# Feed-forward weights loaded in six pieces over two units, and identity transposes on TensorE in the four gaps of the end

## The chip, the cores and the metric

One Trainium2 chip, all 8 of its cores, which work on their own without talking to each other. The metric is device time in microseconds (us) of one execution, which is that of the slowest core. Engines: PE is TensorE (PEld its weight loads), DVE is VectorE, ACT is ScalarE, POOL is GpSimd, and SP is SyncE, which here only issues DMAs. TensorE's clock has two granted levels in these profiles, 2.4 GHz (1.00) and 1.2 GHz (0.50).

## The reference, cut to what matters

```python
x = _attn(_ln(x, g1, b1), _ln(x, g1, b1), Wq1, Wk1, Wv1, Wo1, bo1) + x   # self-attention, 2048 keys
x = _attn(_ln(x, g2, b2), context, Wq2, Wk2, Wv2, Wo2, bo2) + x          # context, 1601 keys
x = _geglu_ff(_ln(x, g3, b3), Wp, bp, Wf, bf) + x

def _geglu_ff(x, Wp, bp, Wf, bf):
    h = x @ Wp + bp
    a, gate = jnp.split(h, 2, axis=-1)
    return a * jax.nn.gelu(gate, approximate=False) @ Wf + bf
```

x has 2048 tokens of 256 numbers, all in float32; attention has 16 heads of 64. Wp is 256 x 2048 (2 MB) and Wf is 1024 x 256 (1 MB).

## The kernel before

Each core owns 256 of the 2048 tokens as queries and computes the keys and values of all tokens itself. The work goes by **units**: a unit is a pair of heads, units 0 to 7 are the first layer (16 tiles of 128 keys each), units 8 to 15 the second (13 tiles, the last with 65 keys). In a unit TensorE makes per tile the transposed scores (`scores`, L800 and L806), ScalarE takes their exponential (L1020), GpSimd adds up the sums (L773), and TensorE multiplies with the values (`weighted_values`, L820). Into these tiles are laced the jobs that get the next units ready: queries `q`, keys in four chunks `k0` to `k3`, maxima `m0` to `m7`, values `v`, and for the unit just done the sum (`sum`) and the output projection (`y`). Precise products are made of a high and a low part, so a weight is split into `hi` (a copy on ScalarE) and `lo` (a subtraction on VectorE).

The order is written out by hand. `PLACES[u]` has one line of words for each tile of unit u; a word is a job, done by each engine in its own queue at that place. `BETWEEN` has the same for the stretches ahead of unit 0, between the layers, and for the **end** between unit 15 and the feed-forward. SP walks through the same table and does the words that are DMAs:

- a word `kN` also stands for two copies within SBUF to `k_one` (L696), which a unit's scores need from their second matmul on;
- `row` is a copy of the row of maxima into `q_lo` (L703, 2 KB), which the same matmul needs; it is issued late in the unit ahead;
- `lk`, `qk`, `wk`, `wo`, `wv` load or split the small weights of later units (`lk` on SP waits until all four key chunks of the next unit are projected);
- `lff` stands once, in unit 12, and loads Wp into a half of `v_sb` and Wf into `ctx_stage` (L729, L730).

All of these DMAs leave through SP's one queue. The matmul that waits for `k_one` and `q_lo` is the second of a unit's first tile:

```python
if t == 0 and a == 0:
    pe.wait_ge(keys_copied, 32 * K_CHUNKS * (u + 1))
    pe.wait_ge(rows_placed, 16 * (u + 1))
```

The words `ff0` to `ff11` of units 14 and 15 split the loaded feed-forward weights.

The end has four jobs in TensorE's order: the last sum, `yt.0` and `yt.1` (output projection of the two query tiles, L932), `lt.2.0` and `lt.2.1` (transposes of the two normalised tiles, L938). Between them VectorE and ScalarE make reciprocals, add, take the mean and variance, and normalise. Then the feed-forward: 8 steps f of 12 matmuls for gate and up (L994), and for each f 6 matmuls down (L975), two steps behind.

Of the kernel before, what the change touches and what calls it, by code (L numbers as in the profile page):

```python
# [11 lines left out]
P = 128  # L12
# [6 lines left out]
FF = 1024  # L19
# [176 lines left out]
for _u in (9,):  # L196
# [12 lines left out]
        "pv wk wo",  # L209
        "y qk wv",  # L210
    )
for _u in (10, 11, 13,):
    PLACES[_u] = (
        "k0 q",
        "lk",
        "m0 k1 pv",
        "m1 k2 k3",
        "m2",
        "pv",
        "m3 pv m4",  # L220
        "qk v0 m5",
        "v1 v2 m6",
        "m7",
        "sum wk pv v3 row",
        "pv",
        "y wo wv",
    )
for _u in (12,):
    PLACES[_u] = (
        "k0 q",  # L230
        "lk",
        "m0 k1 pv lff",
        "m1 k2 k3",
        "m2",
        "pv",
        "m3 pv m4",
        "qk v0 m5",
        "v1 v2 m6",
        "m7",
        "sum wk pv v3 row",  # L240
        "pv",
        "y wo wv",
    )
# [63 lines left out]
def unit_jobs(u):  # L307

    layer, T = layer_of(u), u + 1
    S = LAYERS[layer].steps  # L310
    ahead = T < UNITS
    within = ahead and layer_of(T) == layer
    values = [("v", Q, n) for Q, n in VALUES.get(u, ())]
    wv = WEIGHTS.get(u)

    def jobs_of(word):
        kind, n = word.rstrip("0123456789"), word.lstrip("abcdefghijklmnopqrstuvwxyz")
        n = int(n) if n else 0
        if kind == "q":
            return [("q", T)] if within else []  # L320
        if kind == "k":
            return [("k", T, n)] if ahead else []
        if kind == "m":
            return [max_job(T, n)] if within else []
        if kind == "row":
            return [("row", T)] if within else []
        if kind == "v":
            return values[n:n + 1]
        if kind in ("sum", "y"):
            return [(kind, u - 1)] if u not in (0, PAIRS) else []  # L330
        if kind == "ctx":
            return [("ctx", 2 * u - 2 + n)] if 1 <= u <= 4 else []
        if kind == "wk":
            return [("wk", u + 2)] if u + 2 < UNITS else []
        if kind == "wv":
            return [("wv", wv), ("load_wv", wv + 1)] if wv is not None else []
        if kind == "qk":
            return [("load_q", u + 3)] if u + 3 < UNITS else []
        if kind == "lk":
            return [("load_k", u + 2)] if u + 2 < UNITS else []  # L340
        if kind == "wo":
            return [("load_wo", T)] if u > 0 and T < UNITS else []
        if kind == "lb":
            return [("load_bias", n)]
        if kind == "lff":
            return [("load_ff",)]
        if kind == "ff":
            return [("ff", n)]
        if kind in ("pv", "exp"):
            return [(kind,)]  # L350
        raise ValueError(word)

    return [[job for word in line.split() for job in jobs_of(word)] for line in PLACES[u]]


# [117 lines left out]
def xattn_block(nc, x, ctx, cols, bias, wqk, wv, wo, wp, wf, out):  # L473
# [4 lines left out]
    with stack:  # L478
# [156 lines left out]
        def taken(job):  # L635
            return work_taken[bank_of[job]]
# [17 lines left out]
        def _(sp):  # L654
# [34 lines left out]
            for step in STEPS:  # L689
                for job in step.jobs:  # L690
                    if job[0] == "k":
                        _, T, j = job
                        start, width = LAYERS[layer_of(T)].key_chunks[j]
                        sp.wait_ge(hi_ready, COUNTS.split[job] + 1)
                        for a in range(2):
                            sp.dma_start(k_one[T % 2][a][0:HALF, start:start + width].bitcast(FP32),  # L696
                                         k_both[T % 2][a][a * HALF:(a + 1) * HALF, start:start + width].bitcast(FP32)
                                         ).then_inc(keys_copied, 16)
                    elif job[0] == "row":
                        T = job[1]  # L700

                        sp.wait_ge(taken(job), uses[job])
                        sp.dma_start(q_lo[T % 2][HALF:HALF + 1, :, :].bitcast(FP32),  # L703
                                     max_rows[:, :].bitcast(FP32)).then_inc(rows_placed, 16)
                    elif job[0] == "load_q":

                        sp.wait_ge(work_ready, number["q", job[1] - 2] + 1)
                        load_q(job[1])
                    elif job[0] == "load_k":

                        sp.wait_ge(work_ready, number["k", job[1] - 1, K_CHUNKS - 1] + 1)
                        load_k(job[1])
                    elif job[0] == "load_wv" and job[1] < QUARTERS:

                        sp.wait_ge(wv_ready, job[1])
                        load_wv(job[1])
                    elif job[0] == "load_bias":
                        sp.wait_ge(bias_added, job[1])
                        load_bias(job[1])
                    elif job[0] == "load_wo":  # L720
                        sp.wait_ge(work_ready, number[last_y(job[1] - 2)] + 1)
                        load_wo(job[1])
                    elif job[0] == "load_ff":


                        sp.wait_ge(values_used, FIRST_TILE[PAIRS + 2 * PER_QUARTER])
                        for k in range(2 * CTX_GROUPS):
                            sp.wait_ge(taken(("ctx", k)), uses["ctx", k])
                        sp.dma_start(w_p_raw, wp.rearrange("p c n -> p (c n)")).then_inc(up_loaded, 16)  # L729
                        sp.dma_start(w_f_raw, wf.rearrange("p f n -> p (f n)")).then_inc(down_loaded, 16)  # L730
            for j in range(Q_TILES):
                sp.wait_ge(result_ready, j + 1)
                sp.dma_start(out_dram[:, j, :], x_own[:, j, :]).then_inc(out_stored, 16)
# [43 lines left out]
        def _(pe):  # L777
# [48 lines left out]
            def max_pair(job):  # L826
# [6 lines left out]
                for a in range(2):  # L833
                    n = COUNTS.max_number[job] + a
                    if n >= 3:
# [2 lines left out]
                                     k_both[T % 2][a][:, start:start + width],  # L838
                                     start=True, stop=True).then_inc(max_ready, 1)

            def work_job(job, unit_tiles):
                kind, work = job[0], work_of(job)

                if uses[job] > 1:
                    pe.wait_ge(taken(job), uses[job] - 1)
# [117 lines left out]
                    behind.append(step.tile)  # L963


            pe.wait_ge(ff_weights_ready, FF_PIECES)
            pe.wait_ge(ff_input_hi, Q_TILES)
            pe.wait_ge(out_copied, UNITS)
# [34 lines left out]
        def _(act):  # L1003
# [19 lines left out]
            def job_part(job):  # L1023
# [13 lines left out]
                if kind == "ff":  # L1037
                    k = job[1]
                    if k == 0:

                        act.wait_ge(up_loaded, 16)
                        act.wait_ge(values_used, FIRST_TILE[UNITS - PER_QUARTER])
                    if k == UP_PIECES:

                        act.wait_ge(down_loaded, 16)
                        act.wait_ge(scores_ready, FIRST_TILE[UNITS - 1])
                    raw, hi, _ = ff_piece(k)
                    nc.scalar.copy(hi, raw).then_inc(ff_hi_ready, 1)
                    return
# [321 lines left out]
```

## Time and profile before

| what | value |
|---|---|
| runs of the kernel before | 561.02 us median of 3 (560.24 to 562.35) |
| the profiled execution | 559.93 us |
| its span on the slowest core, 4 | 557.5 us (the eight cores: 553.5 to 557.5 us) |
| busy share of PE, DVE, ACT, POOL on core 4 | 94%, 68%, 53%, 52% |
| chain of work that ended last, by engine | PE 85%, DVE 8%, DMA 3%, the rest under 2% each |

The span runs from a core's first to its last instruction; the time of an execution has some 2.4 us more. The profile gives the granted clock in slices, and a trace per core from which waits, DMA issues and single stretches can be read.

### The profile page before, as it was taken

The page shows a single profiled execution, that of the slowest core. Times are in us where ns is not written, and L with a number is a line of the kernel's source. Part 1 is how long each engine was busy: PE and PEld are TensorE (multiplying, and loading weights), DVE is VectorE, ACT ScalarE, POOL GpSimd, SP SyncE. Part 2 cuts the span into 40 slices and gives each one's busy share as a digit, 9 for nine tenths or more (in the row PEclk, how much of TensorE's full clock was granted, in tenths as well). Part 3 has the DMA queues.
Part 4 walks back from the last instruction along what each step waited for, and adds up shares of the span by engine and source line. Part 5 has one row for each costly group of instructions (what it writes and reads, how often), then busy time and mean ns, then how long its engine had stood idle before and what let it go on. Part 6 is the DMA issues. An engine that isn't in the chain of part 4 may idle for free.

```text
span 557.5 us, 9657 instructions; the slowest of 8 cores (553.5 to 557.5 us)
## 1 busy us (share of the span) xinstructions
PE 525.4 (94%) x3550; PEld 422.1 (76%) x3550; DVE 377.9 (68%) x672; ACT 297.8 (53%) x577; POOL 291.2 (52%) x228
## 2 busy tenths in 40 slices
PE   1699999999999999999999999999999979999877
PEld 1588777878778787787677888778778867776567
DVE  5895747767477674767935457488766746788864
ACT  2456555464554645637364745656464636565631
POOL 5431565736457365573975005675756553777600
PEclk9999999999999999999999999999999988999969
DMA  7623304031040310303121002121221371120000
GB/s 193 179 52 73 75 1 96 1 81 43 11 96 1 85 39 22 85 11 77 37 55 34 29 20 69 31 70 36 63 64 35 101 214 44 36 60 11 0 2 20
DMA packets 21980, 31.40 MB, mean 56 GB/s; under 512 B 3373, under 2 KB 15918, under 8 KB 21678
## 3 DMA queue, kind: packets, MB, share of 16 engines
q1 hardware_dynamic: 21934, 30.79, 21.4%
q8 instruction: 29, 0.48, 0.3%
q14 instruction: 17, 0.14, 0.1%
HBM read 15.53 MB, written 0.26 MB: 28 GB/s over the span
## 4 chain that ended last, share of the span: by engine, by line
PE 85%; DVE 8%; DMA 3%; ACT 1%; issue 1%; SPq 1%; DVEq 0%; ACTq 0%
PE attn_out L820 18%; PE work L874 13%; PE scores L800 11%; PE work L888 11%; PE max_scores L837 9%; PE scores L806 9%; DVE part_max L1165 3%; DMA k_one<-k_both 2%; PE work L900 2%; PE work L926 2%; PE scores L888 2%; PE max_scores L994 2%; PE work L918 1%; DMA v_sb<-x 1%; PE scores L975 1%; DVE v_sb L1146 1%
## 5 line engine op out<-in xcount | busy, mean ns | idle before, releaser
L773 POOL TENSOR_TENSOR sums<-sums,probs 128x512 f32<-128x512 f32 (+1 forms) x194 | 252.4, 1301 | 102.6 <-ACT probs L1020 93.7
L1020 ACT ACTIVATE probs<-scores 128x512 f32<-128x512 f32 (+1 forms) x232 | 133.6, 598 | 94.8 <-PE scores L806 77.8
L1165 DVE TENSOR_REDUCE part_max<-max_scores 128x1 f32<-128x512 f32 (+2 forms) x256 | 147.0, 627 | 28.8 <-PE max_scores L837 26.9
L800 PE MATMUL scores<-q_hi,k_both 128*128 128x256 f32 (+1 forms) x464 | 129.4, 302 | 0.4 <-ACT probs L1020 0.4
L806 PE MATMUL scores<-q_lo,k_one 65*128 65x256 f32 (+1 forms) x464 | 120.9, 284 | 3.3 <-DMA k_one<-k_both 3.3
L1222 DVE TENSOR_TENSOR k_both<-work,k_both 64x512 fp32r<-64x512 f32 (+2 forms) x122 | 76.6, 628 | 56.6 <-ACT k_both L1074 55.2
L800 PEld LDWEIGHTS scores<-q_hi,k_both 128*128 128x128 f32 (+1 forms) x464 | 87.2, 188 | 24.7 <-issue 19.4
L820 PE MATMUL attn_out<-probs,v_sb 128*64 128x256 f32 x824 | 104.1, 387 | 0.0
L806 PEld LDWEIGHTS scores<-q_lo,k_one 65*128 65x128 f32 (+1 forms) x464 | 87.5, 189 | 5.8 <-DMA k_one<-k_both 3.6
L1074 ACT CAST k_both<-work 64x512 fp32r<-64x512 f32 (+2 forms) x122 | 64.9, 532 | 31.4 <-PE work L874 30.1
L773 POOL TENSOR_TENSOR sums<-probs 128x512 f32<-128x512 f32 x16 | 20.6, 1285 | 114.2 <-ACT probs L1020 110.6
L837 PE MATMUL max_scores<-k_both,q_hi 128*128 128x512 f32 (+2 forms) x256 | 79.3, 387 | 1.0 <-DVE part_max L1165 0.4
L820 PEld LDWEIGHTS attn_out<-probs,v_sb 128*64 128x64 f32 x824 | 53.6, 136 | 34.4 <-issue 8.1
L1086 ACT COPY v_sb<-work 128x512 f32<-128x512 f32 (+1 forms) x44 | 25.1, 572 | 47.3 <-PE work L888 47.1
L837 PEld LDWEIGHTS max_scores<-k_both,q_hi 128*128 128x128 f32 x256 | 42.1, 189 | 10.8 <-issue 4.5
L888 PE MATMUL work<-w_v_parts,xn_hi 128*128 128x256 f32 x232 | 43.2, 288 | 0.0
L888 PEld LDWEIGHTS work<-w_v_parts,xn_hi 128*128 128x128 f32 x232 | 35.0, 189 | 3.5 <-issue 1.9
L1222 DVE TENSOR_TENSOR q_lo<-work,q_hi 64x256 fp32r<-64x256 f32 x28 | 11.8, 421 | 28.0 <-ACT q_hi L1079 27.8
L1227 DVE RECIPROCAL sum_recip<-work 128x256 f32<-128x256 f32 x14 | 24.5, 1753 | 3.6 <-PE work L918 3.6
L1257 DVE TENSOR_TENSOR x_own<-x_own,work 128x512 f32<-128x512 f32 x14 | 9.6, 686 | 21.7 <-PE work L926 21.7
L888 PE MATMUL work<-w_v_parts,xn_lo 128*128 128x256 f32 x116 | 23.3, 282 | 0.0
L1079 ACT CAST q_hi<-work 64x256 fp32r<-64x256 f32 x56 | 20.6, 367 | 3.2 <-PE work L900 2.6
(160 smaller groups left out, 703.9 us busy)
## 6 DMA issues: line engine op xcount, KB each, us to landing
k_one<-k_both SPq DMA_DIRECT2D x64, 128.0 KB, 2.3
k_one<-k_both SPq DMA_DIRECT2D x48, 100.0 KB, 2.2
v_sb<-x SPq DMA_DIRECT2D x4, 512.0 KB, 6.6
w_v<-wv SPq DMA_DIRECT2D x8, 256.0 KB, 2.6
w_q<-wqk SPq DMA_DIRECT2D x16, 128.0 KB, 2.3
w_k_raw<-wqk SPq DMA_DIRECT2D x16, 128.0 KB, 2.3
w_o<-wo SPq DMA_DIRECT2D x16, 128.0 KB, 2.0
v_sb<-wp SPq DMA_DIRECT2D x1, 2048.0 KB, 10.3
```

Source lines behind the costliest of these rows:

```text
L773: nc.gpsimd.tensor_tensor(acc, probs[0:rows, (g - 1) % RING, :] if t == 1 else acc, probs[0:rows, g % RING, :], ALU.add).then_inc(sums_add ...
L800: nc.tensor.matmul(dst, k_both[b][a][:, cut], q_hi[b][a][:, :], start=True, stop=False)
L806: last = nc.tensor.matmul(dst, k_one[b][a][:, cut], q_lo[b][:, a, :], start=False, stop=True)
L820: last = nc.tensor.matmul(out_bank[a * HALF:(a + 1) * HALF, 0:QUERIES], values_of(Q)[0:m, t, col:col + HALF], probs[0:m, g % RING, a * QUE ...
L837: nc.tensor.matmul(max_banks[n % 3][:, 0:width], q_hi[T % 2][a][:, i * P:(i + 1) * P], k_both[T % 2][a][:, start:start + width], start=Tru ...
L874: last = nc.tensor.matmul(work[:, 0:width], (w_k_hi, w_k_lo)[part // 2][0:rows, part % 2, :], src[0:rows, start:start + width], start=(n = ...
L888: last = nc.tensor.matmul(work[0:m, (t % 2) * QUARTER:(t % 2 + 1) * QUARTER], src[0:rows, t * P:t * P + m], w_v_parts[Q % 2][0:rows, part, :],
L1020: nc.scalar.activation(probs[0:m, g % RING, :], score_banks[g % 2][0:m, :], ACT.Exp, scale=SCALE).then_inc(probs_ready, 1)
L1074: last = nc.scalar.copy(k_both[T % 2][a][rows, start:start + width], work[rows, 0:width])
L1086: nc.scalar.copy(values_of(Q)[0:m, 2 * n:2 * n + tiles, :], work[0:m, 0:tiles * QUARTER].rearrange("p (t n) -> p t n", n=QUARTER)).then_in ...
L1165: nc.vector.tensor_reduce(part_max[:, a * Q_TILES + i, j:j + 1], max_banks[n % 3][:, 0:width], AX.X, ALU.max).then_inc(max_taken, 1)
L1222: last = nc.vector.tensor_tensor(lo, work_of(job)[rows, 0:width], hi.bitcast(FP32), ALU.subtract)
```

## The change

Three edits. First, `lff` becomes six words: `lff0` to `lff3` load a quarter of Wp each (512 KB), in unit 12, and `lff4` and `lff5` half of Wf each (512 KB), in unit 13. Units 12 and 13 get tables of their own for that; all other words stay where they were. Second, the waits of the splits count the pieces (64 for four, 32 for two). Third, `keep_clock(n)` issues n transposes of the identity into the bank `max_scores0`, which nothing reads until the feed-forward starts it anew; 15 stand ahead of `yt.0`, 14 ahead of `lt.2.0`, 9 ahead of `lt.2.1`, and 20 ahead of the feed-forward. They wait for nothing and signal nothing.

```diff
-for _u in (10, 11, 13,):
+for _u in (10, 11,):
...
     PLACES[_u] = (
         "k0 q",
         "lk",
-        "m0 k1 pv lff",
+        "m0 k1 pv",
         "m1 k2 k3",
         "m2",
-        "pv",
-        "m3 pv m4",
+        "pv lff0",
+        "m3 pv m4 lff1",
+        "qk v0 m5",
+        "v1 v2 m6",
+        "m7",
+        "sum wk pv v3 row",
+        "pv lff2",
+        "y wo wv lff3",
+    )
+for _u in (13,):
+    PLACES[_u] = (
+        "k0 q",
+        "lk",
+        "m0 k1 pv",
+        "m1 k2 k3",
+        "m2",
+        "pv lff4",
+        "m3 pv m4 lff5",
...
-                        sp.wait_ge(values_used, FIRST_TILE[PAIRS + 2 * PER_QUARTER])
-                        for k in range(2 * CTX_GROUPS):
-                            sp.wait_ge(taken(("ctx", k)), uses["ctx", k])
-                        sp.dma_start(w_p_raw, wp.rearrange("p c n -> p (c n)")).then_inc(up_loaded, 16)
-                        sp.dma_start(w_f_raw, wf.rearrange("p f n -> p (f n)")).then_inc(down_loaded, 16)
+                        n = job[1]
+                        if n == 0:
+                            sp.wait_ge(values_used, FIRST_TILE[PAIRS + 2 * PER_QUARTER])
+                            for k in range(2 * CTX_GROUPS):
+                                sp.wait_ge(taken(("ctx", k)), uses["ctx", k])
+                        piece = slice(n % 4 * FF, (n % 4 + 1) * FF)
+                        if n < 4:
+                            sp.dma_start(w_p_raw[:, piece],
+                                         wp.rearrange("p c n -> p (c n)")[:, piece]).then_inc(up_loaded, 16)
+                        else:
+                            sp.dma_start(w_f_raw[:, piece],
+                                         wf.rearrange("p f n -> p (f n)")[:, piece]).then_inc(down_loaded, 16)
...
+            def keep_clock(transposes):
+
+
+                for _ in range(transposes):
+                    nc.tensor.transpose(max_banks[0][:, 0:P], ident[:, :], ident[:, :])
+
             def work_job(job, unit_tiles):
                 kind, work = job[0], work_of(job)
+                if job == ("yt", UNITS - 1, 0):
+                    keep_clock(15)
+                elif job == ("lt", 2, 0):
+                    keep_clock(14)
+                elif job == ("lt", 2, 1):
+                    keep_clock(9)
...
+            keep_clock(20)
             pe.wait_ge(ff_weights_ready, FF_PIECES)
...
-                        act.wait_ge(up_loaded, 16)
+                        act.wait_ge(up_loaded, 64)
...
-                        act.wait_ge(down_loaded, 16)
+                        act.wait_ge(down_loaded, 32)
```

What SP issues in unit 12 and early in unit 13, before (each row a DMA, destination and source, with its shape; `x2` stands for two alike in a row):

```order
L696 DMA k_one<-k_both 64x400 x2
L659 DMA w_k_raw<-wqk 128x256
L696 DMA k_one<-k_both 64x400 x2
L729 DMA v_sb<-wp 128x4096
L730 DMA ctx_stage<-wf 128x2048
L696 DMA k_one<-k_both 64x400 x2
L696 DMA k_one<-k_both 64x402 x2
L656 DMA w_q<-wqk 128x256
L703 DMA q_lo<-max_rows 1x4x128
L668 DMA w_o<-wo 128x256
L696 DMA k_one<-k_both 64x400 x2
```

And the same stretch of SP's order after the change, on to the row of unit 14:

```order
L712 DMA k_one<-k_both 64x400 x4
L712 DMA k_one<-k_both 64x402 x2
L749 DMA v_sb<-wp 128x1024 x2
L672 DMA w_q<-wqk 128x256
L719 DMA q_lo<-max_rows 1x4x128
L749 DMA v_sb<-wp 128x1024
L684 DMA w_o<-wo 128x256
L749 DMA v_sb<-wp 128x1024
...
L712 DMA k_one<-k_both 64x402 x2
L752 DMA ctx_stage<-wf 128x1024 x2
L719 DMA q_lo<-max_rows 1x4x128
```

The two large loads stood ahead of four `k_one` copies and of the row of unit 13; now all copies of unit 12 go first, then half of Wp, then the row, then the other half; Wf goes ahead of the row of unit 14.

What TensorE does at the end before, from the last values to the feed-forward (destination bank and operands; the number after a name is a buffer):

```order
L820 MATMUL attn_out<-probs,v_sb 64x256 x12
L918 MATMUL scores0<-probs,ones 64x256 x6
L918 MATMUL scores0<-sums,ones 64x256 x2
L932 MATMUL scores1<-w_o1,o_norm 128x256
L932 MATMUL work1<-w_o1,o_norm 128x256
L938 MATMUL work0<-ident,probs 128x128 x2
L938 MATMUL scores0<-ident,probs 128x128 x2
L994 MATMUL max_scores0<-ctx_hi,xn_hi 128x256 x2
```

And after the change:

```order
L953 MATMUL scores0<-sums,ones 64x256 x2
L868 MATMUL max_scores0<-ident 128x128 x15
L967 MATMUL scores1<-w_o1,o_norm 128x256
L967 MATMUL work1<-w_o1,o_norm 128x256
L868 MATMUL max_scores0<-ident 128x128 x14
L973 MATMUL work0<-ident,probs 128x128 x2
L868 MATMUL max_scores0<-ident 128x128 x9
L973 MATMUL scores0<-ident,probs 128x128 x2
L868 MATMUL max_scores0<-ident 128x128 x20
L1030 MATMUL max_scores0<-ctx_hi,xn_hi 128x256 x2
```

58 transposes have come in, in front of four instructions that wait for VectorE; nothing else on TensorE moved.

## Rows read from the trace of the kernel before

**Rows 1.** The page: TensorE's granted clock in 40 equal slices, in tenths.

```profile
PEclk9999999999999999999999999999999988999969
```

**Rows 2.** The view of cores: spans and mean granted clock.

```profile
core 0: 555.8 us, clock 0.988
...
core 4: 557.5 us, clock 0.985
...
core 6: 557.4 us, clock 0.988
```

**Rows 3.** TensorE's waits, 440 to 475 us, core 4, then core 6: total, times, longest.

```profile
PE scores L806 <- DMA k_one<-k_both: 3.3, 1, 3.3
...
PE scores L806 <- DMA k_one<-k_both: 2.6, 1, 2.6
```

**Rows 4.** SP's timeline on core 4: start, duration, line, DMA.

```profile
427.41 0.64 SPq L703 DMA_DIRECT2D q_lo<-max_rows  x1
...
441.09 0.33 SPq L729 DMA_DIRECT2D v_sb<-wp  x1
441.47 0.43 SPq L730 DMA_DIRECT2D ctx_stage<-wf  x1
...
452.52 0.65 SPq L703 DMA_DIRECT2D q_lo<-max_rows  x1
...
482.12 0.64 SPq L703 DMA_DIRECT2D q_lo<-max_rows  x1
```

**Rows 5.** SP's timeline on core 6, the same two rows of maxima.

```profile
453.46 0.65 SPq L703 DMA_DIRECT2D q_lo<-max_rows  x1
...
481.25 0.64 SPq L703 DMA_DIRECT2D q_lo<-max_rows  x1
```

**Rows 6.** DMA issues on core 4: size, median us from issue to landing.

```profile
v_sb<-wp SPq DMA_DIRECT2D x1, 2048.0 KB, 10.3
```

**Rows 7.** Stretches on core 4: length, busy time (instructions) by engine, then granted clock.

```profile
458.18:463.81 5.63, 5.63 (x18) 4.23 (x20) 1.14 (x2) 2.75 (x7) 0.00 (x0) 0.50 0.10 23
...
535.59:538.90 3.31, 3.31 (x15) 3.31 (x16) 0.96 (x3) 0.70 (x3) 0.00 (x0) 0.50 0.02 5
538.90:554.30 15.40, 15.40 (x130) 15.26 (x129) 9.32 (x24) 3.33 (x7) 0.00 (x0) 1.00 0.00 1
```

**Rows 8.** TensorE's timeline at the end, core 4: start, length, [idle before <- releaser].

```profile
525.74 0.60 PE L918 MATMUL scores<-sums,ones 128*64 128x256 f32 x4
527.93 0.67 PE L932 MATMUL scores<-w_o,o_norm 128*128 128x256 f32 x2 [1.59 <-DVE o_norm L1245]
528.96 1.19 PE L932 MATMUL work<-w_o,o_norm 128*128 128x256 f32 x2 [0.37 <-issue]
531.28 0.66 PE L938 MATMUL work<-ident,probs 128*128 128x128 f32 x2 [1.13 <-DVE probs L1297]
532.81 0.66 PE L938 MATMUL scores<-ident,probs 128*128 128x128 f32 x2 [0.87 <-DVE probs L1297]
535.59 0.77 PE L994 MATMUL max_scores<-ctx_hi,xn_hi 128*128 128x256 f32 x2 [2.12 <-DVE xq_t L1194]
```

**Rows 9.** A stretch of core 6's feed-forward, as in rows 7.

```profile
534.44:540.28 5.84, 5.83 (x27) 5.84 (x28) 2.20 (x6) 1.19 (x4) 0.00 (x0) 0.50 0.01 3
```

**Rows 10.** TensorE's timeline on core 6: the transpose `lt.2.0`.

```profile
530.14 0.66 PE L938 MATMUL work<-ident,probs 128*128 128x128 f32 x2 [1.36 <-DVE probs L1297]
```

**Rows 11.** TensorE's timeline early on core 4: eight transposes.

```profile
25.73 1.04 PE L852 MATMUL work<-ident,v_sb 128*128 128x128 f32 x8
```

**Rows 12.** TensorE's timeline at the start, core 0.

```profile
18.11 2.05 PE L900 MATMUL scores<-xq_t,w_q 128*128 128x256 f32 x4 [3.12 <-DVE xn_hi L1273]
19.95 1.91 PE L852 MATMUL work<-ident,v_sb 128*128 128x128 f32 x8
21.52 0.91 PE L874 MATMUL scores<-xn_hi,w_k_hi 128*128 128x512 f32 x2
22.27 0.63 PE L874 MATMUL scores<-xn_lo,w_k_hi 128*128 128x512 f32 x2
```

More of the change, by code:

```diff
@@ L345, in jobs_of @@
         if kind == "lff":
-            return [("load_ff",)]
+            return [("load_ff", n)]
         if kind == "ff":
```

## The prediction

> **What bounds the kernel now.** TensorE is busy nearly all the time (the table above), so I first read the page's row of its granted clock [rows 1]: full nearly everywhere, with two dips, in slices 33 and 34 (446 to 474 us) and from slice 37 on (the end). Both dips are places where TensorE had stopped before. Then the view of cores [rows 2], because the slowest core is the time: core 4 has 557.5 us and core 6 has 557.4; the others lie at 555.8 or less. So a gain counts only so far as both of these get it.
>
> The first dip: from 440 to 475 us TensorE waits once, for a copy to `k_one`, 3.3 us on core 4 and 2.6 on core 6 [rows 3]. SP's timeline shows what stands ahead of that copy: the two loads of the feed-forward weights, 3 MB, issued at 441.09 and 441.47, before the last copies and before the row of maxima at 452.52 [rows 4]. The 2 MB alone took 10.3 us to land [rows 6], some 200 KB a microsecond; 3 MB at that pace, with the copies behind, end at about 457 to 458, so that the row issued at 452.52 and the last copies sat in the queue for some 4 us. The distance of the rows of maxima measures a unit: 25.11 us for unit 12 (427.41 to 452.52), 29.60 for unit 13 (452.52 to 482.12). After the wait the clock stands at 0.50 up to 463.81, with 5.63 us of TensorE work in that stretch [rows 7].
>
> The second dip: after the last sum TensorE waits for VectorE four times, 1.59, 1.13, 0.87 and 2.12 us, with a short 0.37 between [rows 8], and the feed-forward begins at half speed. On core 4 that lasts 3.31 us of it [rows 7], on core 6 5.84 us [rows 9]. After it TensorE is busy without a gap to the last product.
>
> **The change part by part: the loads.** All key copies of unit 12 now go ahead of the weights; then 1 MB, then the row, then 1 MB; the last 1 MB goes after the key copies of unit 13. What was late (copies and row of unit 13) has at most 1 MB ahead of it. At 200 KB a microsecond that is 5.2 us; issued about 443.5 (SP was through with the four remaining copies by then or shortly after), it lands by 450, and the row is issued at 452.52. So I take the wait as gone. The splits that need the weights come in units 14 and 15, for each piece at least a unit (23 us) after its issue, so their larger counts cost nothing; without that cover they would hold ScalarE's queue, and with it the exponentials.
>
> What is unit 13 worth without the wait? It has fewer value products than unit 12: one tile's 5 instead of four tiles' 20, 15 fewer at 0.118 us (15.40 us for 130 at full clock [rows 7]), so 25.11 - 1.77 = 23.3. Core 6 as a check: its unit took 27.79 us [rows 5]; less the 2.6 of wait that is 25.2, and what is left over is of the size of a shorter dip. I take 23.4. Gain: core 4 29.60 - 23.4 = **6.2 us** (3.3 wait, and half of the 5.63 us at half speed, 2.8, which agrees), core 6 27.79 - 23.4 = **4.4 us**. Bounds: the wait alone (3.3 and 2.6) if the slow clock cost nothing else, and 0.6 more than I take if some of the other small waits of unit 13 go too.
>
> **The transposes.** Their price: eight transposes of the same shape at full clock took 1.04 us [rows 11]; less the tail of the last one that is about 0.11 each. At half speed eight took 1.91 [rows 12], 0.22 each. At full clock 15, 14, 9 and 20 of them take 1.65, 1.54, 0.99 and 2.2 us. The gaps are 1.59, then (core 6, whose `yt` ran at full clock) 1.36 [rows 10], 0.87 and 2.12 [rows 8]. So each batch is as long as its gap, and overruns by 0.06, 0.18, 0.12 and 0.08; a batch starts before the instruction ahead has drained, so I take 0.2 us of cost together (0 to 0.44). VectorE and ScalarE have nothing to do with them.
>
> What they may give: a full clock through the end. Then `yt.1` takes 0.67 as `yt.0` did and not 1.19 (core 4 only); of these 0.52 VectorE passes on perhaps 0.3, as it is busy with the mean and variance at that time (0 to 0.52). The last `lt` pair, at 0.66, loses about 0.28. The feed-forward gains half of its slow stretch: 1.65 on core 4, 2.92 on core 6. Taken back: at full clock step f=2 has to wait for the product of f=0 with just f=1's 12 matmuls (1.42 us) in between, where all later steps have 18 (2.13) and show no wait; 0.15 (0 to 0.4). Sum: core 4 0.3 + 0.28 + 1.65 - 0.2 - 0.15 = **1.9 us**, core 6 0.28 + 2.92 - 0.2 - 0.15 = **2.85 us**.
>
> Do transposes hold the clock? No stretch of before has transposes alone. The nearest is core 0's start [rows 12]: after 3.12 idle us TensorE does 2.05 us of matmuls and 1.91 us of transposes, all at half speed, and within the next pair of matmuls the clock rises (the pair takes 0.91, the next one 0.63). So a stretch of work of which nearly half was transposes raised the clock. I read it as: they count, at least in part. The Trainium skill, page "TensorE: Matmul & The Clock Gate", section "Part 4: PE-mode transpose", says otherwise: the full clock does not engage for transposes, since they are not counted as busy in the way matmuls are. By that rule the end would go as the third rival below has it, 559.6 us instead of this sum. Core 0's rise speaks against the rule, but not for transposes alone, so that rival keeps a chance.
>
> **The sum.** Core 4: 557.5 - 6.2 - 1.9 = 549.4. Core 6: 557.4 - 4.4 - 2.85 = 550.15, now the slowest; core 0 starts from 555.8, and the other cores have such a wait and such an end too. The span falls by 7.35 us, and the profiled execution's 559.93 becomes 552.6. The median of the three runs was 1.1 above the profiled one; part of that spread comes from the wait that goes, so I add half: **553.1 us**, 1.4% faster. A measurement of this kernel can tell about 0.5% from no change, 2.8 us.
>
> **The rivals.**
>
> *Held, but not on every core.* Gaps of about 0.4 us stay open behind `yt.0` and `lt.2.0`, and eight cores must all stay up. If the clock falls once on the core that then is slowest, up to the 2.9 us return: 554.6 to 556.5.
>
> *The loads still make a row late.* Wf is issued after unit 13's last key copies and has to land before the row of unit 14, which comes some 1.8 us earlier in its unit than unit 13's did. By 200 KB a microsecond 1 MB has about a microsecond to spare. If it is late, unit 14 begins 0.5 to 1.5 us late, and a dip of the clock as in unit 13 (core 6's 25.2 - 23.4 = 1.8, core 4's 2.8) may come with it: 555 to 557.5. At 557.5 the loads have given back nothing on core 6.
>
> *Transposes don't hold the clock, which falls when it did.* Then 14, 9 and 20 of them run at 0.22: 3.1, 2.0 and 4.4 us in gaps of 1.13, 0.87 and 2.12, so core 4's feed-forward starts up to 5.4 us later and is still slow at first: 557.5 - 6.2 + 5.4 = 556.7, and 559.6 for the median by the same reckoning. Against it speaks the rise on core 0 [rows 12]. The Trainium skill's page "TensorE: Matmul & The Clock Gate", section "Part 4: PE-mode transpose", would have it so.
>
> *Slower: transposes don't hold the clock, and it falls as soon as they begin.* All 58 at 0.22 are 12.8 us in 6.1 us of gaps, each before an instruction that VectorE's answer has long released, so everything behind them is 6.7 us late. Core 6: 557.4 - 4.4 + 6.7 = 559.7, so 562.6: slower than before, and by over 0.5% as soon as the loads give core 6 less than 3.2 us. Against it: on core 4 the clock fell only after `yt.0`, though TensorE did nothing in the gap before (`yt.0` took 0.67, `yt.1` 1.19 [rows 8]).
>
> **How the numbers follow.** Chances: the forecast 0.66 (551 to 554.5), held on some cores only 0.12, a late row 0.08, not held 0.09, not held from the first 0.05. The range takes the first three, with 0.6 more gain in unit 13, no overrun and no addition for the median at its low end: 550.8 to 557.5; the likeliest one's own is 551 to 554.5. Faster by over 0.5%: 0.86, the first three. The third rival lies within 0.5%, the last one on the border: same 0.11, slower 0.03.
>
> **What would show it.** Unit 13 should take 23 to 24 us on every core, with no wait for `k_one` at its start and the clock full; the row of unit 14 should come in time. At the end the granted clock should stay at 1.00 from the last sum to the last product on every core; the batches should take 1.65, 1.54, 1.0 and 2.2 us; the feed-forward should begin about 8.9 us after the last sum (9.25 - 0.3 - 0.28 + 0.2 on core 4) and run for about 17.3 (144 products at 0.118, the wait of f=2 and a tail). The prediction is wrong if transposes of 0.22 us stand in the gaps, if the dip in unit 13 stays on any core, or if it moves to the start of unit 14.

## The result and the profile after

In the same session the changed kernel took 553.52 us (median of 4 runs, 553.37 to 553.65) and the kernel before 560.63 us (median of 4, 559.76 to 562.35): a ratio of 0.9869 (95% interval 0.9845 to 0.9894), 1.3% faster. In a later session the ratio was 0.9879 (0.9863 to 0.9896). No median or ratio here counts three executions of these sessions, two of the kernel before (607.54 and 622.74 us) and one of a variant (610.79 us), in which all four cores of one die had a mean granted clock of 0.81 to 0.86.

The page's row of the granted clock, which had two dips [rows 1], has neither left; the 8 in its last slice is a level of core 4 that comes below:

```profile
PEclk9999999999999999999999999999999999999998
```

The view of cores after: span and mean granted clock.

```profile
core 4: 551.2 us, clock 0.995
core 5: 550.5 us, clock 0.995
core 6: 548.5 us, clock 1.000
```

Six cores have 0.999 or 1.000 (548.5 to 550.2 us), cores 4 and 5 do not; that remainder comes below. Core 6, one of the two slowest before [rows 2], is now one of the two fastest.

**Unit 13.** SP's timeline on core 4 after; lines 749 and 752 are the pieces of Wp and Wf, line 719 the rows of maxima.

```profile
453.29 0.66 SPq L719 DMA_DIRECT2D q_lo<-max_rows  x1
453.99 0.43 SPq L749 DMA_DIRECT2D v_sb<-wp  x1
...
469.99 1.09 SPq L752 DMA_DIRECT2D ctx_stage<-wf  x2
476.72 0.65 SPq L719 DMA_DIRECT2D q_lo<-max_rows  x1
```

The rows of maxima are now 476.72 - 453.29 = 23.43 us apart, where they were 29.60 [rows 4]. From the first score of unit 13 to that of unit 14 all eight cores take 23.42 us, to the hundredth; before it was 25.87 to 29.58. The view of TensorE's waits is empty from 440 to 475 us on core 4, where a wait of 3.3 us for `k_one` stood [rows 3]. What ended that wait was the last of the four key copies behind the loads, and not the row of maxima: the chain of work that ended last, in the kernel before on core 4, goes through it (start, length), and by the trace's semaphore events the last key copy landed within 0.1 us of TensorE's start on all eight cores, 0.1 to 1.3 us behind the row.

```profile
445.13 13.00 DMA k_one<-k_both
458.18 0.58 PE scores L806
```

Such copies now take 2.2 us from issue to landing (core 4 after, 440 to 472 us):

```profile
k_one<-k_both SPq DMA_DIRECT2D x4, 100.5 KB, 2.2
```

The clock is full (stretches: length, busy time by engine, granted clock, DMA share, GB/s):

```profile
455.00:480.00 25.00, 25.00 (x170) 19.84 (x168) 18.31 (x33) 14.65 (x30) 16.85 (x14) 1.00 0.46 129
```

**The end.** TensorE's timeline on core 4 after; line 868 is the filler, and the other rows answer to [rows 8].

```profile
520.35 0.60 PE L953 MATMUL scores<-sums,ones 128*64 128x256 f32 x4
520.88 1.86 PE L868 MATMUL max_scores<-ident 128*128 128x128 f32 x15
522.57 0.63 PE L967 MATMUL scores<-w_o,o_norm 128*128 128x256 f32 x2
523.57 0.67 PE L967 MATMUL work<-w_o,o_norm 128*128 128x256 f32 x2 [0.37 <-issue]
524.08 1.69 PE L868 MATMUL max_scores<-ident 128*128 128x128 f32 x14
525.61 0.40 PE L973 MATMUL work<-ident,probs 128*128 128x128 f32 x2
525.85 1.15 PE L868 MATMUL max_scores<-ident 128*128 128x128 f32 x9
527.13 0.41 PE L973 MATMUL scores<-ident,probs 128*128 128x128 f32 x2
527.37 2.35 PE L868 MATMUL max_scores<-ident 128*128 128x128 f32 x20
529.50 0.48 PE L1030 MATMUL max_scores<-ctx_hi,xn_hi 128*128 128x256 f32 x2
```

The four long gaps are closed and nothing behind them is later. From the end of the last sum (520.95) to the start of the feed-forward (529.50) it is 8.55 us, and 8.55 to 8.57 on every core; before it was 8.80 to 9.25. The transposes start 0.11 us apart, the price at full clock. The feed-forward takes 17.8 us on six cores, where it took 19.0 to 20.2.

**Cores 4 and 5.** There it takes 18.9 and 18.8 us. A stretch of it on core 4, and about the same one on core 6, columns as above:

```profile
536.90:548.50 11.60, 11.51 (x86) 11.29 (x85) 5.97 (x17) 1.90 (x4) 0.00 (x0) 0.81 0.00 0
```

```profile
536.90:546.50 9.60, 8.81 (x73) 8.46 (x71) 5.57 (x14) 1.43 (x3) 0.00 (x0) 1.00 0.00 0
```

From 536.9 us on core 4 was granted 0.81, a level between the two seen before the change, and kept it to its last product. A product there starts 0.133 us behind the one ahead, and 0.118 at full clock. It costs 18.9 - 17.8 = 1.1 us, on the slowest core.

**Where the time came from**, by core. Core 6: unit 13 4.38 us, the end (31.88 - 29.16) 2.72, and 1.69 because its first score came that much earlier (46.88 us, 48.57 before): 8.79 of the 8.83 us by which its span fell. Core 4: unit 13 6.16, the end (31.17 - 30.23) 0.94, less 0.80 because its first score came later: 6.30 of 6.33. When the first score comes hangs on when a core's first inputs are normalised: the first turn began at 11.00 us (core 4) and 11.61 (core 6) before, at 11.94 and 10.41 after. That changes from execution to execution, and with it which core is the slowest.

### The profile page after: what moved, and what is told of

The parts are those of the page before. It is cut to its first block, busy times and chain, and to the rows that moved or that the text cites. A ratio compares the mean times of both kernels' runs of the same rounds, so it can differ in the third digit from the quotient of the medians.

```text
span 551.2 us, 9777 instructions; the slowest of 8 cores (548.5 to 551.2 us)
## 1 busy us (share of the span) xinstructions
PE 526.2 (95%) x3608; PEld 425.3 (77%) x3608; DVE 378.0 (69%) x672; ACT 297.5 (54%) x577; POOL 291.6 (53%) x228
## 4 chain that ended last, share of the span: by engine, by line
PE 89%; DVE 7%; DMA 1%; ACT 1%; issue 1%; SPq 0%; DVEq 0%; ACTq 0%
PE attn_out L843 19%; PE work L909 13%; PE work L923 11%; PE scores L823 11%; PE max_scores L860 10%; PE scores L829 9%; DVE part_max L1201 3%; PE work L961 2%; PE scores L923 2%; PE work L935 2%; PE max_scores L1030 2%; PE work L953 1%; DMA v_sb<-x 1%; PE max_scores L868 1%; PE scores L1011 1%; DVE v_sb L1182 1%
```

## The experiments

Two theories were to be told apart for each half. Loads: the wait is gone because the pieces now stand behind the key copies, and half of Wp behind the row of maxima too, which the loads had delayed (the place), or because no piece is over 512 KB (the size). End: transposes hold the clock as matrix products do, or the clock would have stayed for another reason. Line numbers in the rows are those of each variant.

### Each half alone

The loads alone:

```diff
-                    keep_clock(15)
+                    keep_clock(0)
```

and so for the other three. 

> The six pieces at their new places, without any of the 58 transposes. If the two halves of the change add up as in the prediction, unit 13 takes 23.4 us on every core without a wait, the end goes as before (feed-forward 8.8 to 9.25 us after the last sum, granted clock 0.50 for 7 to 10 us), and the time is 555.5 to 557 us, so about 0.8% under the kernel before. Rival: if the stall in unit 13 only shifted the clock's dip and the end owed part of its slow stretch to it, the end is better too and the time is near 554. If the third level of the clock (0.81, seen in the feed-forward of the changed kernel on two cores) comes from the transposes, it is absent here.

Measured: 555.1 us, ratio 0.9906 (0.9886 to 0.9925), a little under the range expected. Unit 13 takes 23.42 to 23.44 us on every core, and the end is that of before: 30.6 to 31.6 us, the feed-forward 8.80 to 8.95 after the last sum and 19.0 to 20.0 long. TensorE's timeline on core 6 shows the last gap as it was, and a product pair at 0.63 behind it where one takes 0.40 at full clock:

```profile
530.32 0.77 PE L1030 MATMUL max_scores<-ctx_hi,xn_hi 128*128 128x256 f32 x2 [2.12 <-DVE xq_t L1230]
530.88 0.63 PE L1030 MATMUL max_scores<-ctx_hi,xn_lo 128*128 128x256 f32 x2
```

The transposes alone, with both weights whole at their old place:

```diff
-        "m0 k1 pv",
+        "m0 k1 pv lff",
...
+                        sp.dma_start(w_p_raw, wp.rearrange("p c n -> p (c n)")).then_inc(up_loaded, 16)
+                        sp.dma_start(w_f_raw, wf.rearrange("p f n -> p (f n)")).then_inc(down_loaded, 16)
```

> The 58 transposes with both weights loaded whole at the old place. If the halves add up: the wait of 2 to 3.5 us and the dip of unit 13 stay (unit 13 26 to 30 us), the end stays at full clock with the feed-forward 8.6 us after the last sum, and the time is 557 to 558.5 us. Rival: if the end's clock was held by something else than the transposes (the smoother run-up through unit 13), the end is slow as before and the batches of 14, 9 and 20 run at 0.22 us each: 563 us or more.

Measured: 557.83 us (median of 5), ratio 0.9955 (0.9939 to 0.997). The end takes 29.16 to 29.2 us on all eight cores, at full clock; unit 13 takes 24.96 to 30.12, with this wait on core 5:

```profile
PE scores L824 <- DMA k_one<-k_both: 3.1, 1, 3.1
```

The halves give 0.94% and 0.45%, 1.39% together, and the whole change 1.31%: they add, within their intervals.

### The loads: place or size

Whole again (2 MB and 1 MB), but behind the row of unit 13; the transposes stay:

```diff
-        "pv lff0",
-        "m3 pv m4 lff1",
+        "pv",
+        "m3 pv m4",
...
-        "pv lff2",
-        "y wo wv lff3",
+        "pv lff",
+        "y wo wv",
...
-        "pv lff4",
-        "m3 pv m4 lff5",
+        "pv",
+        "m3 pv m4",
```

> The changed kernel with both weights loaded whole (2 MB and 1 MB, as before), but issued after the row of unit 13 instead of ahead of it; the transposes stay. If what cost was the order in SP's one queue, and not the size of a transfer, there is no wait in unit 13 (23.4 us) and none at unit 14, and the time is that of the changed kernel, 553.5 us within 0.5. Rival: if 3 MB in one go are too much in any place, the copies and the row of unit 14 come late in turn, a wait of 1 to 3 us stands at the start of unit 14 with a dip of the clock behind it, and the time is 556 to 559.

Measured: 553.11 us, ratio 0.9878 (0.9858 to 0.9898); unit 13 23.42 to 23.45 us and unit 14 24.15 to 24.17, no wait for a transfer, though 3 MB go out within a microsecond (SP's timeline, core 4):

```profile
452.62 0.64 SPq L719 DMA_DIRECT2D q_lo<-max_rows  x1
453.59 0.34 SPq L747 DMA_DIRECT2D v_sb<-wp  x1
453.99 0.42 SPq L748 DMA_DIRECT2D ctx_stage<-wf  x1
```

The two key copies issued behind them, from 457.30, take 10.5 us to land here, but unit 14 needs them only at 478 us.

The other way about, all six pieces at the old place and none at the new ones:

```diff
-        "m0 k1 pv",
+        "m0 k1 pv lff0 lff1 lff2 lff3 lff4 lff5",
...
```

> The changed kernel with all six pieces issued one behind the other at the old place, ahead of the last key copies of unit 12. If the order in the one queue is what cost, the wait at the start of unit 13 is back, 1.9 to 3.5 us, and unit 13 takes 25 to 30 us; the time is that of keep_only, 557 to 559 us. Rival: if pieces let the copies behind them through sooner than whole loads, the wait is well under 1.9 us.

Measured: 559.63 us in one execution; the wait is back, 4.6 us on core 4 and 2.1 to 4.7 by core (1.9 to 3.5 expected), and unit 13 takes 27.39 to 30.39 us. SP's timeline, TensorE's first wait, and two stretches of core 4, all of this variant:

```profile
441.93 2.34 SPq L749 DMA_DIRECT2D v_sb<-wp  x4
444.32 1.40 SPq L752 DMA_DIRECT2D ctx_stage<-wf  x2
...
453.36 0.65 SPq L719 DMA_DIRECT2D q_lo<-max_rows  x1
```

```profile
460.29 0.58 PE L829 MATMUL scores<-q_lo,k_one 65*128 65x256 f32 x1 [4.58 <-DMA k_one<-k_both]
```

```profile
453.00:457.00 4.00, 2.71 (x18) 1.80 (x16) 1.68 (x4) 1.46 (x3) 2.53 (x2) 1.00 1.03 243
457.00:461.00 4.00, 0.71 (x3) 0.71 (x4) 0.00 (x0) 0.00 (x0) 0.00 (x0) 0.64 0.48 101
```

The last columns are to be read here: the DMA engines are full (1.03) until past 457 us, and TensorE gets on at 460.29. The row was issued at 453.36 into that, but it was again a key copy that landed last, 0.5 us behind the row: the last of four, issued at 447.76. So the place decides and not the size; six pieces at the wrong place are no better than two.

How much may stand ahead of the row alone, behind all key copies? Four pieces, 2 MB:

```diff
-        "m3 pv m4 lff1",
+        "m3 pv m4 lff1 lff2 lff3",
...
-        "pv lff2",
+        "pv",
...
-        "y wo wv lff3",
+        "y wo wv",
```

> The changed kernel with all four pieces of Wp (2 MB, not 1 MB) ahead of the row of unit 13; the rest as it was. At the 200 KB a microsecond of the trace before, 2 MB issued at about 443.5 us end at about 454 to 455, so the row issued at 452.5 comes some 0.5 to 2 us late: a wait at the start of unit 13 of that length, with or without a dip of the clock, and unit 13 at 24 to 27 us. Rival: if the small copy does not have to wait for the pieces ahead of it, there is no wait and unit 13 takes 23.4 us.

Measured: 552.45 us in one execution, unit 13 23.41 to 23.44 us on every core, no wait. The expectation missed. SP's timeline and the stretches around the row on core 4 show why:

```profile
443.29 2.97 SPq L749 DMA_DIRECT2D v_sb<-wp  x4
...
452.13 0.66 SPq L719 DMA_DIRECT2D q_lo<-max_rows  x1
```

```profile
452.00:453.00 1.00, 1.00 (x9) 0.47 (x8) 0.77 (x3) 0.70 (x2) 0.00 (x0) 1.00 0.88 335
453.00:454.00 1.00, 1.00 (x8) 0.92 (x7) 0.00 (x0) 0.46 (x1) 0.93 (x1) 1.00 0.14 52
```

The DMA engines ran nearly empty at about 453, some 10 us after the first piece went out (443.29) and a microsecond after the row was issued. So the pace of 2 MB in 10.3 us [rows 6] was about right; I had put the end at 454 to 455, and a row issued into the last microsecond of the queue is not late at all: it landed 1.7 us after its issue, as in the variant with the whole loads behind it, where nothing stood ahead of it. All 3 MB between the key copies and the row were not tried.

### The end: what fills the gaps

Identity products in place of the transposes, half as many (8, 7, 5 and 10), each as long as two transposes:

```diff
-                    nc.tensor.transpose(max_banks[0][:, 0:P], ident[:, :], ident[:, :])
+                    nc.tensor.matmul(max_banks[0][:, 0:P], ident[:, :], ident[:, :], start=True, stop=True)
```

> The changed kernel with plain float32 products of the identity in the place of the transposes, 8, 7, 5 and 10 of them; one such product takes TensorE as long as two of the transposes, so the gaps are filled as far. If transposes count for the clock like products, nothing changes: clock full at the end, 553.5 us within 0.3. Rival: if transposes count for less and only just held it, products hold it no better, but the third level of 0.81 may come on more cores, since they use the array more: up to 1 us slower.

Measured: 552.88 us, ratio 0.9867 (0.9851 to 0.9883), the end 29.2 to 29.6 us at full clock on every core: the same as with transposes.

Fewer transposes, 8, 7, 4 and 10 for half, 4, 3, 2 and 5 for a quarter (the four counts alone are edited):

> The changed kernel with about half the transposes in each gap: 8, 7, 4 and 10. If a gap must be filled nearly whole to hold the clock, it falls on several cores and the end is 30 to 32 us long on these. If half is enough, the clock stays full on all cores and the end is 29.0 to 29.2 us, with the feed-forward 8.5 us after the last sum (no batch overruns its gap). I expect the clock to fall on some cores and not on others.

> The changed kernel with 4, 3, 2 and 5 transposes in the gaps of the end in place of 15, 14, 9 and 20. Half of them held the clock at 1.00 on every core, with 0.57 to 0.87 us left idle in each gap. With a quarter some 1.0 us of the first and third and 1.4 us of the last gap stay idle. If any interruption of the long gaps is enough: clock 1.00 to the end on every core, 552.5 to 553.2 us. If the idle time that stays counts: the clock falls on some or all cores as in the kernel before, feed-forward 18.5 to 20 us there, 553.5 to 555.2 us. The second is taken as likelier.

Measured, in one execution each: with half 552.89 us, clock 1.000 on all eight cores, the end 29.2 to 29.6. My first expectation missed: half is enough. With a quarter 554.72 us, and the clock falls on every core, 5.5 to 8.8 us after the last sum, for 3.4 to 6.8 us; the feed-forward takes 19.0 to 20.2 (on cores 4 and 5 with the level of 0.81 on top). TensorE's timeline behind the last batch, half (core 4), then a quarter (core 2), with what stayed idle in brackets:

```profile
529.64 0.47 PE L1030 MATMUL max_scores<-ctx_hi,xn_hi 128*128 128x256 f32 x2 [0.87 <-DVE xq_t L1230]
529.95 0.40 PE L1030 MATMUL max_scores<-ctx_hi,xn_lo 128*128 128x256 f32 x2
```

```profile
528.20 0.59 PE L1030 MATMUL max_scores<-ctx_hi,xn_hi 128*128 128x256 f32 x2 [1.41 <-DVE xq_t L1230]
528.59 0.63 PE L1030 MATMUL max_scores<-ctx_hi,xn_lo 128*128 128x256 f32 x2
```

The last batch alone (0, 0, 0, 20):

> The changed kernel with transposes in the last of the four gaps alone (20, ahead of the feed-forward). The clock then falls as it did before, during the yt and lt steps, so the 20 start at half speed. If transposes raise the clock as products do, they count as the first part of the climb: 20 at 0.22 us take up to 4.4 us in a gap of 2.1 to 2.6, the feed-forward begins 1.5 to 2.3 us later than in loads_only (10.4 to 11.1 us after the last sum), but less of it is slow, 0 to 3.5 us of it at 0.50; the end is 30 to 31.5 us long. Rival: if transposes only keep a clock from falling and cannot raise one, the feed-forward is slow for 3.3 to 6 us as in loads_only, and the end is 32.5 to 34 us long.

Measured: 555.25 us in one execution, no better than the loads alone. The clock falls 2.9 to 5.3 us after the last sum, before the 20 begin. TensorE's timeline on core 4 shows them at 0.22 us each, twice the gap that they were to fill:

```profile
527.93 4.47 PE L868 MATMUL max_scores<-ident 128*128 128x128 f32 x20
```

The feed-forward begins 10.27 to 10.77 us after the last sum in place of 8.80 to 8.95, and then takes 17.8 to 18.4 us in place of 19.0 to 20.0: the gain there is given back at its start. The third rival had put 4.4 us for these 20 at half clock. Filler held a clock that was up; once it was down, filler delayed.

### The 0.81, and a filled start

No profile of a variant on the second session's chip had the level of cores 4 and 5. So the changed kernel ran once more, unaltered, beside one with the same filler in gaps of the start.

> The changed kernel once more, unaltered, beside the next one. The question is the granted clock of 0.81 that cores 4 and 5 had in the feed-forward of its first profile, and that none of the variants with the same end had. If that level belongs to the chip or the session of that first run: no core below 1.00 between 26 us and the last 4 us, feed-forward 17.8 us on every core, and a median near that of the variants, 552.5 to 553.2 us. If it belongs to this kernel (its 58 transposes in front of the feed-forward): 0.81 again on one or more cores from about 5 us into the feed-forward, those cores 0.8 to 1.2 us longer than the others, median 553.3 to 553.8 us.

Measured: 553.23 us, ratio 0.9879, on a third session's chip. The profiled execution has no 0.81, and 552.80 us; in the other three, two to four cores show 0.994 or 0.995 as cores 4 and 5 did, always both of a pair (4 and 5, or 4 to 7), and they take 552.91, 553.54 and 554.15. The traces of those three were not kept, so that it is the same level is read from these means alone. Neither of the two expectations holds alone. By such means and the profiles, the level comes and goes between executions of one program: in all four of the first session, in three of four here, in the profile of the quarter-filled kernel (cores 4 and 5, from 537.5 us) and in that of the filled start below (6 and 7), and in none of the ten executions, on the second session's chip, of the four kernels with half or more of the end's gaps filled and no wait in unit 13 (products, whole loads behind the row, half, four ahead), where no core shows less than 0.997. What sets it was not found.

The start:

```diff
+                if job == ("turn", 0, 0):
+                    keep_clock(48)
+                elif job == ("turn", 1, 0):
+                    keep_clock(8)
+                elif job == ("q", 0):
+                    keep_clock(26)
```

> The changed kernel with the same transposes in three gaps of the start as well: 48 ahead of the first turn, which TensorE reaches 10 us before its input is there, 8 ahead of the third and 26 ahead of the first query projection (idle 1.04 and 3.12 us there). In the trace of the changed kernel the query projection, the turn behind it and the first key products run at half clock, from 19.2 to 24.6 us on core 4, 5 us of work. If filling holds the clock at the start as it does at the end, TensorE has 1.00 from before 19 us, that work takes about half, and the kernel gains what VectorE doesn't eat (VectorE has a stretch without a gap from 9.95 to 21.7 us there): 1 to 2.5 us, so 551 to 552.5 us. If the start is bound by VectorE and the transfers: 0 to 0.5 us. If the transposes stay at half clock in the start, the first batch ends about 13 us and pushes the first turn by 1 us: up to 1 us slower.

Measured: 553.0 us, ratio 0.9874 (0.9859 to 0.9889), the same as without. TensorE's timeline at the start, core 1, first of the changed kernel run again, then of the filled start:

```profile
10.51 1.94 PE L887 MATMUL work<-ident,v_sb 128*128 128x128 f32 x8 [10.51 <-DVE v_sb L1182]
...
17.73 2.05 PE L935 MATMUL scores<-xq_t,w_q 128*128 128x256 f32 x4 [3.12 <-DVE xn_hi L1309]
...
24.75 0.66 PE L887 MATMUL scores<-ident,v_sb 128*128 128x128 f32 x4 [0.91 <-DVE q_lo L1258]
...
28.56 0.62 PE L860 MATMUL max_scores<-k_both,q_hi 128*128 128x512 f32 x2
```

```profile
1.53 7.59 PE L868 MATMUL max_scores<-ident 128*128 128x128 f32 x48 [1.53 <-POOL ident L763]
10.09 1.09 PE L893 MATMUL work<-ident,v_sb 128*128 128x128 f32 x8 [0.96 <-DVE v_sb L1188]
...
17.39 1.10 PE L941 MATMUL scores<-xq_t,w_q 128*128 128x256 f32 x4 [0.74 <-DVE xn_hi L1315]
...
23.48 1.12 PE L893 MATMUL scores<-ident,v_sb 128*128 128x128 f32 x4 [2.71 <-DVE q_lo L1264]
24.39 1.92 PE L893 MATMUL work<-ident,v_sb 128*128 128x128 f32 x8
...
28.13 0.62 PE L860 MATMUL max_scores<-k_both,q_hi 128*128 128x512 f32 x2
```

Up to the first turn TensorE does nothing but 48 transposes, 0.21 us apart at first and 0.11 from some point between 4.3 and 7.3 us on, by core: transposes alone raised the clock, which rows 12 had left open. So it came up early (turn 1.09 for 1.94, projection 1.10 for 2.05), yet from the first turn to the last row it is 28.13 - 10.09 = 18.04 us, against 28.56 - 10.51 = 18.05. The work that became faster waits longer for VectorE's `q_lo`, 2.71 for 0.91, and behind that gap the clock falls (eight transposes 1.92, not 1.04). So one more batch, in that gap:

```diff
+                elif job == ("turn", 2, 1):
+                    keep_clock(22)
```

> The kernel with the filled start, with 22 transposes more in the one gap left there: TensorE stood idle 2.70 us for VectorE's q_lo, from 22.2 to 24.9 us on core 2, and the clock fell to 0.50 for 3.41 us right behind it, on seven of eight cores at about the same place. If that fall ate what the filled start had gained: no core below 1.00 between 8 us and the last 4 us, the 3.4 us of work behind the gap take half, and the kernel is 0.8 to 1.7 us below the filled start, 551.3 to 552.3 us. If VectorE sets the pace there in any case: the clock is held and the time is that of the filled start, 552.7 to 553.2 us.

Measured: 551.58 us (median of 5, 551.26 to 552.73), ratio 0.9847 (0.983 to 0.9863), the fastest of all. Core 1 again:

```profile
10.35 1.09 PE L895 MATMUL work<-ident,v_sb 128*128 128x128 f32 x8 [1.67 <-DVE v_sb L1190]
...
20.87 2.56 PE L868 MATMUL max_scores<-ident 128*128 128x128 f32 x22
23.75 0.66 PE L895 MATMUL scores<-ident,v_sb 128*128 128x128 f32 x4 [0.32 <-DVE q_lo L1266]
24.24 1.04 PE L895 MATMUL work<-ident,v_sb 128*128 128x128 f32 x8
...
27.21 0.62 PE L860 MATMUL max_scores<-k_both,q_hi 128*128 128x512 f32 x2
```

27.21 - 10.35 = 16.86 us: 1.2 less, all of it behind the gap. From the first turn to the first score of the attention all eight cores take 35.61 to 35.65 us. With the filled start alone it was 36.8 to 37.1 on seven cores, and 35.61 on core 0, the one whose clock did not fall behind that gap; in the changed kernel run again 36.5 to 37.9. The median is 1.65 below the changed kernel run again, but that was on another chip, and the two ratios' intervals just touch; by the traces the start gives 0.8 to 2.3 us by core, 1.2 on most. On cores 2, 3 and 6 the clock still fell once, at 11 to 13 us, about when the first turn began, and was up again at 14.5 to 16; these cores show no cost of it.

## Why the prediction was right, and where it was off

The forecast was 553.1 us, and 553.52 were measured: direction, size and both mechanisms hold, but that the two are within 0.4 us is in part luck, as single cores missed by more and in both directions. By its steps:

- **The wait for `k_one` goes and unit 13 takes 23.4 us.** Right: 23.42 on all eight cores, gains of 6.16 and 4.38 us on cores 4 and 6 where 6.2 and 4.4 were put. That it is the place and not the size is shown by the two variants of place and size. Copies and row were both late, as put, but the copies were later, and ended the wait.
- **At 200 KB a microsecond, 1 MB ahead of the row lands in time.** It did, though 1.5 us later than put: on core 4 it went out from 444.44 and was through at about 451.5, not by 450; the row was issued at 453.29. 2 MB ahead of the row cost nothing either. The rival of a late row of unit 14 did not come: unit 14 took 24.15 to 24.18 us on every core, as before.
- **Transposes hold the clock.** Right, on all eight cores, at 0.11 us each. The Trainium skill's page "TensorE: Matmul & The Clock Gate", section "Part 4: PE-mode transpose", has it that the full clock does not engage for transposes; here 58 of them, half as many, and products in their place all held the clock at 1.00, and 48 of them alone raised it at the start, so in this kernel the measurement decides against that rule.
- **Overrun 0.2 us.** None: the instruction behind each batch starts where it does on an undelayed core of before: 1.6, 4.66 and 6.18 us after the last sum. On core 4 0.29 of the 0.52 us of `yt.1` was passed on, as put (0.3). So the feed-forward began at 8.56 us and not 8.9.
- **The feed-forward runs for 17.3 us.** 17.8: mis-sized by 0.5. On core 6 the wait of f=2 is 0.15 as put, and the product behind it takes 0.10 more; two products of the last step down take 0.21 more, and the first pair 0.07. The remaining 0.1 I did not place. With the step above the end came to 2.72 us on core 6 for 2.85, two errors that nearly cancel.
- **Core 6 is the slowest, with 550.15 us of span.** This step failed. Core 6 had 548.5 us, since its first inputs came 1.2 us earlier than in the profiled execution of before; core 4 was slowest, with 551.2 against 549.4 put, 0.8 of it from a later start and 1.1 from the level of 0.81. I had treated a core's start as fixed, and it differs from execution to execution by up to 2 us. The maximum over eight cores moves less than a single core, which helped the total come out close.
- **A third level of the clock** was in none of my cases. It took 1.1 us on a slowest core. The profiled execution run again, which was without it, took 552.80 us.
- **Slips of reading and of sums that the forecast did not rest on.** The second low slice of the clock's row is 39, not 37. The terms named for the low end of the range give 551.8 and not 550.8, and 2.9 us returned give 556.0 at most and not 556.5. The third rival was worked out on core 4 alone; on core 6 the same overruns give about 561 us, not 559.6.

The chance of 0.12 for a clock that falls on some cores had its reason in the gaps left open. In the half-filled kernel 0.56 to 0.88 us of each gap stayed and the clock held; in the quarter-filled one, with 0.89 to 1.42, it fell.

## What to carry to other kernels

Where a big transfer shares a queue with small ones on the critical path, look for the small copies that it will stand ahead of and move it behind them; the one that hurts most is the last of them to land, here the key copies and not the row. Cutting the transfer up adds nothing if the place is right and saves nothing if it is wrong. Where TensorE stops several times in front of dense work, fill the gaps with transposes or products that nobody reads while the clock is still up, in all of the gaps ahead of the work and not in the last alone, and check each batch against its gap: half was enough here, a quarter was not. A core that runs sooner into its next wait can lose the gain to a fall of the clock there, until that gap is filled too.

## What was not expected of the hardware

A granted clock of 0.81 (0.8125 in the records) in the last 10 to 12 us of the feed-forward, on two to four cores of a die at a time, always in pairs, in some executions and not in others. It costs 1.1 us on a core. Through the attention before it all eight cores had 1.00 with TensorE as busy (25.00 of 25.00 us from 455 to 480 us on core 4). The Trainium skill's page "TensorE: Matmul & The Clock Gate", section "Part 1: The HAM clock gate", has a limiter that takes a whole die to 13/16 once three of its cores run dense products; the level agrees with the 0.8125 seen here, but here all eight cores had run dense products at 1.00 until the feed-forward, and in the profiled execution two cores of a die were at it and the other two at 1.00.
